# Query layout through DRAM and output turns on VectorE in a two-layer cross-attention kernel

## The diff under test

Queries: the product is made with features on the partitions (the operands trade places and the columns of Wq are reordered on the host). POOL writes two plain parts, SP writes them to q_dram (three DMAs for a pair of units) and loads each unit's 128x512 q_stack tile from there. The load stands in SP's order ahead of the unit's key loads, and waits for the three writes to land. The query product's place in the plan is 6 steps earlier. The fixed row of one and zeros is written once.

Outputs: DVE turns the value bank in 32x32 blocks as it reads it, takes the reciprocal and multiplies from SBUF, and for every second unit turns the pair into att_t. In layer 1 POOL adds the bias. att_t has two buffers. "turn q", "turn o" and "turn att" leave PE, DVE and ACT.

```diff
 # prologue
-        self.step("load rest")
         self.fold("q")
         self.product("q", 0)
         self.fold("v")
         self.step("read mask")
-        self.ring("turn q", 0)
-        self.ring("turn q", 1)
+        self.write_keys(None)
+        self.load_queries(0)
+        self.load_queries(1)
+        self.step("load rest")
 # main_products
-            todo.append(((2 * pair - 2) * NT, (2 * pair - 3) * NT, ("q", pair)))
+            todo.append(((2 * pair - 2) * NT - 6, (2 * pair - 3) * NT - 6, ("q", pair)))
 # enter_unit
+            self.ensure("q", (u + 2) // 2)
+            self.write_keys(None)
+            self.load_queries(u + 2)
             self.next_stack = u + 2
             if u in self.rows_at:
                 self.load_stack()
-            self.ensure("q", (u + 2) // 2)
-            self.turns.append((self.vector_free + 2000, "turn q", u + 2))
 # buffers
-        q_nat = sb("q_nat", [P, 2, QT * 8, 64], F32R)
+        q_parts = sb("q_parts", [P, 2, 2, S], F32R)
-        att = sb("att", [P, QT, H])
-        att_t = sb("att_t", [P, KT, S])
+        o_pair = sb("o_pair", [P, 2, S // 32, 32])
+        att_t = sb("att_t", [P, 2, KT, S])
 # tensor
-                        done = engine.matmul(work[:, n, 0:P], xt_sb[rows, z % 2, k, n * P:(n + 1) * P],
-                                             wq[rows, k, col * P:(col + 1) * P],
+                        done = engine.matmul(work[:, n, 0:P], wq[rows, k, col * P:(col + 1) * P],
+                                             xt_sb[rows, z % 2, k, n * P:(n + 1) * P],
-                elif kind == "turn q":      # 4 transposes of 128x128, u = 0..63
-                elif kind == "turn o":      # 2 transposes of 128x128, u = 0..63
-                elif kind == "turn att":    # 64 transposes of 128x128 in all
 # vector
-                    engine.tensor_copy(o_sb[:, u % 2, :], value_bank[:, 0:S]).then_inc(s_o_sb, 1)
+                    engine.transpose(o_sb[:, u % 2, :, :].rearrange("p b e -> p (b e)"), value_bank[:, 0:S])\
+                        .then_inc(s_o_sb, 1)
-                elif kind == "read turn q": # q_stack copy, 128x512
-                elif kind == "read turn o": # reciprocal, two products into att
+                elif kind == "finish":
+                    u, = a
+                    z, k = u // UB, u % UB // 2
+                    mine = o_pair[:, k % 2, :, HD * (u % 2):HD * (u % 2 + 1)]
+                    e.wait_ge(s_o_sb, u + 1)
+                    engine.reciprocal(recip[:, u % 2, :], o_sb[:, u % 2, :, HD]).then_inc(s_dve, 1)
+                    e.wait_ge(s_dve, own + 1)
+                    engine.tensor_tensor(
+                        mine, o_sb[:, u % 2, :, 0:HD],
+                        recip[:, u % 2, :].rearrange("p (b o) -> p b o", o=1).broadcast_to([P, S // 32, HD]),
+                        ALU.mult).then_inc(s_dve, 1)
+                    own += 2
+                    if u % 2:
+                        if z >= 2:
+                            e.wait_ge(s_made["o"], made["o", z - 2])
+                        e.wait_ge(s_dve, own)
+                        engine.transpose(att_t[:, z % 2, k, :], o_pair[:, k % 2, :, :].rearrange("p b e -> p (b e)"))\
+                            .then_inc(s_att, 1)
 # gpsimd
+                elif kind == "finish" and a[0] >= L0 and a[0] % 2:
+                    engine.tensor_tensor(att_t[:, z % 2, k, :], att_t[:, z % 2, k, :],
+                                         col_bias[:, 2, k:k + 1].broadcast_to([P, S]), ALU.add).then_inc(s_att_bias, 1)
 # sync
+                elif kind == "write q":
+                    pair, = a
+                    first = 2 * pair % 4
+                    e.wait_ge(s_part, split_done["q", pair])
+                    for u in (2 * pair - 4, 2 * pair - 3):
+                        if u >= 0:
+                            e.wait_ge(s_q[u % 3], 16 * (u // 3 + 1))
+                    for r, part in QPARTS:
+                        engine.dma_start(raw(q_dram[first:first + 2, :, r, :, :])
+                                         .rearrange("u h d (j s) -> (u h) (d j) s", j=2),
+                                         raw(q_parts[:, pair % 2, part, :])).then_inc(s_qdw[pair % 2], 16)
+                elif kind == "load q":
+                    u, = a
+                    pair = u // 2
+                    e.wait_ge(s_qdw[pair % 2], 16 * 3 * (pair // 2 + 1))
+                    e.wait_ge(s_qx, 16)
+                    if u >= 3:
+                        e.wait_ge(s_scores, 2 * NT * (u - 2))
+                    engine.dma_start(raw(q_stack[:, u % 3, :, :]).rearrange("p j s -> p (j s)"),
+                                     raw(q_dram[u % 4, :, :, :, :]).rearrange("h r d n -> (h r d) n"))\
+                        .then_inc(s_q[u % 3], 16)
```

More of the change, by code:

```diff
@@ L147, in read @@
             self.step("read q", name[1])
+            self.writes.append((self.now + 1, ("write q", name[1])))
         else:
@@ L276, in max_open @@
         unit = self.max_at[half] // (self.CHUNKS // 2)
-        return unit < self.UNITS and unit <= min(self.stacked, self.at_unit + ahead) and ("turn q", unit) in self.emitted and \
+        return unit < self.UNITS and unit <= min(self.stacked, self.at_unit + ahead) and unit in self.query_at and \
             unit - self.max_at[1 - half] // (self.CHUNKS // 2) < 2
@@ L305 @@
     EXP, REDUCE, AFTER = 493, 483, 90
-    TURN = {"turn q": 436, "turn o": 218, "turn att": 218, "turn x": 436, "turn mask": 436}
+    TURN = {"turn x": 436, "turn mask": 436}
     def enter(self, mode, half=None, earliest=0.0):
@@ L337, in turn @@
         self.ring(*name)
[L338 to L351, removed]
+        self.scalar_free = max(self.scalar_free, end + self.HOP) + 600
+        self.ring_free[bank] = self.scalar_free + self.HOP
     def ready_turns(self, at):
-        for entry in sorted(self.turns, key=lambda x: (x[1] != "turn o", x[0])):
-            if entry[0] <= at and self.turn_allowed(entry):
+        for entry in sorted(self.turns):
+            if entry[0] <= at:
                 self.turn(entry)
[L358 to L361, removed]
     def need(self, *name):
@@ L435, in ready @@
         if kind == "o":
-            return ("turn att", n, self.QT - 1, 0 if n == 2 * self.B - 1 else 1) in self.emitted
+            return self.finished_units >= self.UB * (n + 1) - (2 if n == 2 * self.B - 1 else 0)
         if kind in "kv":
@@ L459, in choose @@
         name = self.current[2]
-        if name[0] == "o" and self.at == 2 * self.KT - 2 and ("turn att", name[1], self.QT - 1, 1) not in self.emitted:
+        if name[0] == "o" and self.at == 2 * self.KT - 2 and self.finished_units < self.UB * (name[1] + 1):
             return None
@@ L520, in enter_unit, with load_queries @@
             self.turns += [(self.vector_free, "turn x", (u + 4 - L0) // UB, q) for q in range(QT)]
+    def load_queries(self, u):
+        self.step("load q", u)
+        self.arrival = max(self.arrival, max(self.free) + 2000) + self.LOAD_QUERY
+        self.query_at[u] = self.arrival
     def load_stack(self):
@@ L575, in values @@
         if self.values_done % self.NT == 0:
-            self.vector_free = max(self.vector_free, end + self.HOP) + 400
+            self.vector_free = max(self.vector_free, end + self.HOP) + 450
             self.value_free = self.vector_free + self.HOP
-            self.turns.append((self.vector_free + 200, "turn o", u))
+            self.step("finish", u)
+            self.vector_free += 600 + u % 2 * 450
+            self.finished_units = u + 1
         self.ready_turns(self.free[0])
@@ L657, in advance @@
                 max(0.0, max(self.ring_free[self.ring_turn % len(self.ring_owner)],
-                             self.stack_at[self.max_at[row] // (CHUNKS // 2)]) - self.begins("half", row))
+                             self.stack_at[self.max_at[row] // (CHUNKS // 2)],
+                             self.query_at[self.max_at[row] // (CHUNKS // 2)]) - self.begins("half", row))
             work_wait = self.work_wait()
@@ L874, in cross_attention_pair @@
         s_kdw = [sem(f"s_kdw{i}") for i in range(2)]
+        s_qdw = [sem(f"s_qdw{i}") for i in range(2)]
+        s_q = [sem(f"s_q{i}") for i in range(3)]
         s_kst = [sem(f"s_kst{i}") for i in range(3)]
@@ L881, in cross_attention_pair @@
         MASK_LOADS = 3 * B
[L882 to L884 removed]
+        CONSTS = 6
+        IDENT, V_ONES = 2, CONSTS
+        X_ROWS, Q_ROWS = 3, 2
         kst_loads, total = [], [0, 0, 0]
@@ L1036, in tensor @@
                     stack_ready(e, z)
-                    e.wait_ge(s_taken["turn q"], u + 1)
+                    queries_ready(e, u)
                     engine.matmul(ring[bank_of["max", u, half, m]][:, 0:MW], q_stack[rows, u % 3, j, q * P:(q + 1) * P],
@@ L1078, in tensor @@
                     done.then_inc(s_value, 1)
-                elif kind == "turn o":
[L1080 to L1086, removed]
-                elif kind == "turn att":
```

(42 more changed lines are left out.)

126 lines of the change are left out of this document (46 added, 80 removed).

## The computation

```python
# layer 0; lin(x, W, A, B) = x @ W + 2.0 * (x @ A @ B)
q = lin(x, Wq, Aq, Bq).reshape(4, 256, 32, 16)
k = lin(ctx, Wk, Ak, Bk).reshape(4, 1601, 8, 16)     # v likewise; both repeated 4 times over heads
attn = softmax(einsum('bhqd,bhtd->bhqt', q, k) / 4)
x = x + lin(einsum('bhqt,bhtd->bhqd', attn, v).reshape(4, 256, 512), Wo, Ao, Bo)
# layer 1
Q = x @ Wq.T + bq                                    # K, V from ctx, 32 heads each
scores = where(mask, einsum('blhd,bvhd->bhlv', Q, K) / 4, -inf)
attn_out = ctx_heads(softmax(scores), V) @ Wo.T + bo
x = layernorm(x + attn_out) * ln_g + ln_b
```

## Where the time went without the edit

| | before |
|---|---|
| median of 3 runs | 1704.35 us |
| profiled execution, its own time | 1703.79 us |
| its span in the trace | 1702.0 us |
| PE busy | 1649.1 us (97%) |
| DVE busy | 1250.2 us (73%) |
| DVE busy in the maxima alone (L1254) | 1054.6 us |
| DVE busy in L1294, the division into att | 22.6 us |
| ACT busy | 1017.0 us (60%) |
| chain that ended last | PE 93%; DVE 3%; ACT 2%; issue 1%; DMA 1% |
| DMA queue q1, share of 16 engines | 39.7% |
| k_dram<-k_parts, issue to landing | 2.7 us |
| mean granted PE clock | 0.986 |

### Its profile

The page is one execution under the profiler, slowest core; times in us unless marked ns, Lnnn a source line. Parts: engine busy times, 40 slices in busy tenths (PEclk is TensorE's granted clock), DMA queues, the critical chain, the costliest instruction groups (busy, mean ns, idle before and its releaser), DMA issues.

```text
span 1702.0 us, 43791 instructions
## 1 busy us (share of the span) xinstructions
PE 1649.1 (97%) x18276; PEld 1174.9 (69%) x18276; DVE 1250.2 (73%) x2771; ACT 1017.0 (60%) x1887; POOL 176.4 (10%) x260
## 2 busy tenths in 40 slices
PE   7999999999999999999999999999999999999997
PEld 4767666676656766666777776877777777776763
DVE  2867777787667888878766777678687777878781
ACT  0255666566656666766656665566566656666565
POOL 2010221101211011121201100000000000000000
PEclk8899999999999999999999999999999999999998
DMA  8725336323253223325534445333553444543320
GB/s 210 154 81 132 90 89 160 59 42 68 81 160 70 32 50 70 70 77 128 115 63 69 83 84 119 54 49 57 75 117 42 62 67 87 91 62 51 56 32 14
DMA packets 71942, 139.17 MB, mean 82 GB/s; under 512 B 20220, under 2 KB 56092, under 8 KB 71744
## 3 DMA queue, kind: packets, MB, share of 16 engines
q1 hardware_dynamic: 71744, 136.38, 39.7%
HBM read 98.36 MB, written 35.93 MB: 79 GB/s over the span
## 4 chain that ended last, share of the span: by engine, by line
PE 93%; DVE 3%; ACT 2%; issue 1%; DMA 1%; SPq 0%; DVEq 0%
PE value L1074 23%; PE ring L1038 14%; PE work L969 13%; PE work L989 13%; PE score L1051 9%; PE score L1056 8%; PE work L1014 4%; PE work L1112 3%; PE work L997 2%; PE ring L1084 1%; PE ring L1026 1%; DVE chunk_max L1254 1%; ACT p_sb L1150 1%; DVE q_stack L1249 1%; PE work L952 1%
## 5 line engine op out<-in xcount | busy, mean ns | idle before, releaser
L1150 ACT ACTIVATE p_sb<-score 124x512 f32<-124x512 f32 (+1 forms) x1664 | 933.0, 597 | 573.0 <-PE score L1051 275.8
L1254 DVE TENSOR_REDUCE chunk_max<-ring 128x1 f32<-128x402 f32 x2048 | 1054.6, 568 | 207.1 <-PE ring L1038 194.4
L1038 PE MATMUL ring<-k_stack,q_stack 64*128 64x402 f32 x2048 | 753.6, 443 | 15.4 <-DVE q_stack L1249 12.4
L1074 PE MATMUL value<-p_sb,v_sb 124*32 124x256 f32 x6656 | 420.5, 385 | 2.0 <-issue 1.6
L1038 PEld LDWEIGHTS ring<-k_stack,q_stack 64*128 64x128 f32 x2048 | 346.3, 186 | 88.2 <-DVE chunk_max L1254 33.0
L1051 PE MATMUL score<-q_stack,k_stack 64*124 64x512 f32 (+1 forms) x832 | 375.4, 507 | 1.5 <-ACT p_sb L1150 1.0
L1056 PE MATMUL score<-q_stack,k_stack 64*124 64x256 f32 (+1 forms) x1664 | 356.5, 321 | 3.5 <-DMA q_stack<-m_dram 1.9
L989 PE MATMUL work<-wv,ctx_sb 64*124 64x128 f32 x3840 | 347.2, 275 | 1.4
L989 PEld LDWEIGHTS work<-wv,ctx_sb 64*124 64x124 f32 x3840 | 323.2, 184 | 8.5 <-PE work L989 5.4
L969 PE MATMUL work<-ctx_sb,wk 64*128 64x402 f32 x1280 | 304.1, 509 | 4.0 <-DMA ctx_sb<-ctxT 2.5
L1074 PEld LDWEIGHTS value<-p_sb,v_sb 124*32 124x32 f32 x6656 | 187.4, 110 | 158.8 <-issue 47.5
(11 more groups left out here) (71 smaller groups left out, 551.2 us busy)
## 6 DMA issues: line engine op xcount, KB each, us to landing
k_stack<-k_dram SPq DMA_DIRECT2D x288, 200.1 KB
k_dram<-k_parts SPq DMA_DIRECT2D x60, 402.0 KB, 2.7
ctx_sb<-ctxT SPq DMA_DIRECT2D x24, 992.0 KB, 12.2
k_dram<-k_parts SPq DMA_DIRECT2D x20, 395.0 KB, 3.4
wq<-l_Wq SPq DMA_DIRECT2D x2, 1024.0 KB, 13.6
xt_sb<-xT SPq DMA_DIRECT2D x4, 512.0 KB, 12.2
wo<-l_Wo SPq DMA_DIRECT2D x2, 1024.0 KB, 7.7
q_stack<-m_dram SPq DMA_DIRECT2D x128, 4.0 KB
```

The source lines that it names most:

```text
L1038: engine.matmul(ring[bank_of["max", u, half, m]][:, 0:MW], q_stack[rows, u % 3, j, q * P:(q + 1) * P], k_stack[rows, 2 * (z % 3) + (u % 2 ...
L1074: done = engine.matmul(value_bank[32 * j:32 * j + 32, 0:S], v_sb[0:tn, seq % 2, i, head * VW:head * VW + 32], p_sb[0:tn, (2 * n + j % 2) % ...
L1150: engine.activation(p_sb[0:tn, n % PLACES, :], score_bank[n % 2][0:tn, :], ACT.Exp, scale=SCALE).then_inc(s_exp, 1)
L1254: engine.tensor_reduce(chunk_max[:, u % 2, half, m // NM, m % NM:m % NM + 1], ring[bank_of["max", u, half, m]][:, 0:MW], AX.X, ALU.max)\
```

## A guess before measuring

PE was taken to bound the kernel nearly everywhere; 1704 us less 59 us of turns plus 11 us of added waits and idle time gave 1656 us, 8 times in 10 between 1632 and 1688 us.

## Measured

Faster: a run takes 1.8% less time than it did.

The changed kernel takes 1673.64 us (median of 4 runs, 1673.07 to 1677.02) against 1704.12 us beside it: a ratio of 0.9823, 95% interval 0.9807 to 0.984. That is 30.5 us less, where 48 us less were forecast.

A forecast was written before the change was run, and what follows sets the result against it.

The forecast's parts named there:

- PE bounds the kernel: Whole span: PE is busy 97% and carries 93% of the last chain, so PE time truly removed should shorten the run.
- the 30 us forecast: DVE: loses the q_stack copy, 43.4 us, gains 13 us of pair turns; falls by roughly 30 us, off the limit.
- The worth of the turns: PE: output, query and attention turns leave, some 59 us of issue time by starts in the timeline.
- The busy sum of 78.5 us: PE: busy time of the three kinds of turn, 40.0 + 28.0 + 10.5 us, taken as an upper bound.
- forecast 25: PE: output turns 17 us plus attention transposes 8 us of issue time saved over 64 units.
- forecast 34: PE: query turns, 0.53 us each for 64 units, 34 us of issue time saved.
- The cost of the longer query path: Split, write and load in SP's one order ahead of key loads; stands against the gain, within 11 us added.
- 5 us at the start: Start of the kernel: first maxima now wait for a DMA round trip, 5 us added.
- 6 us of other idle time: PE: some freed time turns idle as ScalarE and DVE do not get faster in proportion, 6 us added.
- strongest way to the other side: SP at a late query load delays key loads; PE waits over 1 us in 62 units, about 1720 us; slower 0.10.

## Review

### Why the prediction was right in direction and range, and took one term too small

**The main cause of the outcome.** The change takes about 61 us of work from PE, and 30 us of that come back as idle time and low clock. The sum closes on the profiled spans, 1702.0 to 1671.3 us:

| term | us |
|---|---|
| PE busy at 1.2 GHz: 37.5 us before, 68.9 us after; half of the rise is lost | +15.7 |
| PE idle: 52.9 us before, 67.6 us after | +14.7 |
| what is left of the difference of -30.7: work taken from PE | -61.1 |

The third row is worked out from the other two. It assumes that PE's work at the lower clock takes twice as long. That holds up: with the time at 1.2 GHz counted half, PE was busy for 1568.9 to 1572.6 us in the changed kernel and in the eight others that keep its order of PE, though they spent 35 to 77 us of work at 1.2 GHz. The split between clock and idle time is that of one execution; another one of the same span had a mean clock of 0.979 instead of 0.973. The third row also holds what the new order of PE's work changed: with other instructions put ahead of the first maxima the same matmuls took 15.5 us more by this account.

**PE bounds the kernel: right.** PE was 97% busy before and 96% after, and carried 93% and 86% of the chain. DVE fell by 33 us (1250.2 to 1217.3), close to the 30 us forecast: the 32x32 turn of the value bank takes 449 ns where the copy took 423 ns, and the turn of a pair 445 ns.

**The worth of the turns, 59 us, from the starts of neighbours in the timeline: right.** It was about 61 us, and 58 us as the sum of the two parts alone. The busy sum of 78.5 us would have been too high. The split was less exact: with the outputs part alone the same account gives 29 us for the output and attention turns (forecast 25), and with the queries part alone 29 us for the query turns (forecast 34).

**The cost of the longer query path, 5 us at the start and 6 us of other idle time: too small.** This is the step that failed in size: 11 us were forecast and 30 us measured. About 8 of the 30 us lie in the first 110 us (2.9 us of idle time and 4.8 us of low clock), 24 us between 110 and 820 us (14.7 and 9.6 us), and none behind. So the start cost 8 us where 5 were forecast. Its low clock is not the query path's alone: with the outputs part alone, whose queries come as before, 21.1 us were lost to the clock there, against 14.3 us in the kernel before and 19.1 us in the changed one. In layer 0 as a whole some 33 us of PE's work went and 37 us of idle time and low clock came, while layer 1 gained the whole 35 us.

In layer 0 the key loads of an even unit need no buffer that is still in use, so in the kernel before they went out up to 6.7 us before the scores of the unit three back were over. In the changed kernel none of them did from unit 4 on: they went out 0.5 to 4.8 us behind that moment. The query load ahead of them needs those scores over, to free its buffer, and SP works in one order. But where PE stood, another wait of SP ended last. PE stood 2.2 to 4.4 us at the first maximum of units 10, 24, 26 and 28, and each time the last key had landed 0.09 us before it went on. At units 10, 26 and 28 the scores had been over for some 4 us when the query load went out, and what had held SP were the key writes ahead of it, up to 6.9 us at one of them for GpSimd's split. At unit 24 it was the landing of the query writes, for 2.8 us. PE also stood 4.5 us ahead of a score at 508 us, for a row of maxima that came late. Behind the stalls of units 10, 24 and 28 and this one the granted clock was 0.5 for 3.4 or 6.8 us; behind that of unit 26 it did not fall.

With the key loads of layer 0 moved ahead in SP's order and nothing else changed, the kernel took 1649.2 us instead of 1673.6, with the DMA share no lower. PE's idle time fell by 14.9 us and its busy time by 9.0 us although it did the same work, together the 24 us. With only the query load put behind the key loads it took 1663.5 us, and with a fourth query buffer 1665.1 us, with stalls of 2.7 us and more left at units 10, 26 and 28 in both. So the query load with its waits is 9 to 10 us of it, and what else stood ahead of the key loads, key and query writes that wait for GpSimd, the other 14 us.

**The "strongest way to the other side" named half of this mechanism**: SP stands at a query load whose write is late, and key loads behind it come late. That was so at unit 24; at the three other first maxima it was key writes that held SP, which the prediction does not name. It was priced at a little over 1 us in each of 62 units beyond the gain and given as a rival, when it happened in a few units, at 2 to 4 us each and the low clock behind, within the gain. The trace of the kernel before had half of it to read: its SP timeline shows key loads going out ahead of the end of the scores that the new load would wait for.

The Trainium skill's page "DMA: Bandwidth & Descriptors" (section "Two DMAs through the same engine are not ordered") asks that a DMA which reads what another wrote be issued only after a wait on the first one's semaphore. The query load does so. In the trace of the changed kernel SP waited 19.9 us in all at query loads for the writes' landings and 150.8 us for scores, and nothing behind a query load can be issued meanwhile. L1494 is the query load and L21 a wait in front of one; in layer 1 the key loads waited for the same scores in the kernel before.

```profile
SPq L21 <- PE score L1047: 58.5, 11, 7.9
SPq L1494 <- PE score L1047: 45.1, 11, 6.3
SPq L21 <- PE score L1042: 33.4, 11, 11.8
SPq L1494 <- DMA q_dram<-q_parts: 19.9, 5, 7.4
SPq L1494 <- PE score L1042: 13.8, 10, 5.6
```

The Trainium skill's page "TensorE: Matmul & The Clock Gate" (section "HAM oscillation — how this bites in real kernels") tells that a wait for a DMA can let the clock fall, so that the next work runs slow. The trace of the changed kernel agrees: PE was idle from 733.5 to 736.8 us, and the clock was 0.5 from 735.2 us on, for 6.8 us.

**What each part was worth.** The outputs part alone gave the whole gain, 1674.1 us. The queries part alone gave 0.4% (1697.9 us). On top of the outputs part the queries part gave nothing as the change placed it, and 25 us with early key loads (1649.2 us). The outputs part alone was not run with early key loads; PE was idle there for 4.7 us from 110 to 820 us at full clock, so layer 0 had little to give. The queries part alone with early key loads took 1690.8 us, less of a gain than that; its stalls of 2.7 to 5.1 us in front of first maxima stand in layer 1 and explain part of it, and the rest is open.

**Open.** The change writes and reads more through DRAM, and this has a price apart from the order. Three more writes per pair, 12.6 MB, cost 13.5 us on the changed kernel and 12.3 us with early key loads. An eighth of the bytes in as many DMAs cost 7.2 us. With all bytes and no query load waiting for them the cost was 15.5 us, so that wait is not what costs. How the cost splits between SP's time to issue (79 us for the 96 extra writes, 54 us for the small ones) and the bytes is not settled, since those kernels spread by 12 to 14 us. The change's own writes may cost as much, but that was not measured by itself.

**A better version.** With early key loads in layer 0, four query buffers, and the key loads of layer 1 ahead of adjoining writes, the kernel took 1638.2 us, 3.9% under the kernel before, with a mean clock of 0.986. What each of the last two gave was not measured.

### What to carry to other kernels

When a transfer gets a new place in the order of an engine that issues all DMAs, list what it waits for and compare that with what the transfers behind it wait for today; it hands its wait to all of them. Then read from the new order what else has come to stand ahead of them: here the key writes cost more than the new load did. Put loads whose data and buffers are ready ahead of loads and writes that still wait. Price a stall of a bound TensorE with the low clock behind it as well: here 14.7 us of added idle time came with 15.7 us lost at 1.2 GHz.

### What the runs showed of the hardware that was not expected

- Most stalls of PE of 2.2 to 5 us, though not one of 2.8 us, were followed by 3.4 or 6.8 us at a granted clock of 0.5, and what the low clock cost more than before was as large as the added idle time (15.7 and 14.7 us).
- A 32x32 block turn on DVE of 128x256 float32 costs about what a copy does: 449 ns from the value bank against 423 ns for the copy, 445 ns between buffers.
- Three extra 128 KB writes for each pair of units cost 12.3 us over 32 pairs, and 15.5 us when no query load waited for them (both with 12 us of spread). With these writes on the changed kernel key loads of layer 0 landed 12.8 us after issue instead of 12.6.
- The same 17828 matmuls kept PE busy for 1569 us in one order and 1585 us in another, with the time at 1.2 GHz counted half.
